# Alternating two feature products with the first hop, another order in the head, and a row broadcast through DRAM

**Profile.** The page is one execution under the profiler, slowest core; times in us unless marked ns, Lnnn a source line. Parts: engine busy times, 40 slices in busy tenths (PEclk is TensorE's granted clock), DMA queues, the critical chain, the costliest instruction groups (busy, mean ns, idle before and its releaser), DMA issues.

```text
span 369.3 us, 6838 instructions
## 1 busy us (share of the span) xinstructions
PE 342.3 (93%) x2396; PEld 317.9 (86%) x2396; DVE 276.4 (75%) x731; ACT 220.5 (60%) x483; POOL 246.1 (67%) x265
## 2 busy tenths in 40 slices
PE   8269799999999999999999999999999999999990
PEld 6157789898989999898989999898989999898980
DVE  0566669788787969688787969688787969586782
ACT  1328663657677565657677565657677565647531
POOL 2304877686968677786968687786968686746621
PEclk9669999999999999999999999999999999999996
DMA  7999892766839494856848494856744364030222
GB/s 179 191 207 195 125 173 57 131 118 126 142 103 128 115 170 116 142 108 132 132 106 130 110 171 115 145 103 141 126 115 71 104 115 115 2 96 19 57 56 60
DMA packets 87506, 43.84 MB, mean 119 GB/s; under 512 B 37261, under 2 KB 87184, under 8 KB 87472
## 3 DMA queue, kind: packets, MB, share of 16 engines
q1 hardware_dynamic: 86688, 42.48, 60.9%
q10 hardware_dynamic: 704, 0.79, 0.9%
q0 software_dynamic: 80, 0.13, 0.2%
HBM read 35.00 MB, written 8.39 MB: 117 GB/s over the span
## 4 chain that ended last, share of the span: by engine, by line
DVE 56%; ACT 26%; issue 7%; SPq 4%; POOL 2%; PE 2%; DMA 1%; DVEq 0%; POOLq 0%; ACTq 0%
DVE alpha L582 9%; DVE y L618 8%; DVE at L557 7%; DVE h L608 7%; DVE g L595 6%; DVE stats L625 6%; DVE xw L568 6%; ACT alpha_high L458 5%; ACT expo L454 5%; ACT g_high L440 5%; ACT xw L441 5%; ACT expo L448 3%; ACT g_high L464 3%; DVE g_low L574 2%; DVE inv_sum L593 2%
## 5 line engine op out<-in xcount | busy, mean ns | idle before, releaser
L774 POOL TENSOR_TENSOR alpha_low<-alpha,alpha_high 128x512 fp32r<-128x512 f32 x64 | 84.3, 1338 | 19.4 <-ACT alpha_high L458 19.4
L319 PE MATMUL feat_ps<-w_high,xt_high 128*128 128x258 f32 (+1 forms) x256 | 88.7, 346 | 7.3 <-DVE w_low L713 7.3
L321 PE MATMUL feat_ps<-w_high,xt_low 128*128 128x258 f32 (+1 forms) x256 | 88.4, 345 | 0.0
L320 PE MATMUL feat_ps<-w_low,xt_high 128*128 128x258 f32 (+1 forms) x256 | 88.2, 344 | 0.0
L448 ACT ACTIVATE expo<-si_ps,xw 128x512 f32<-128x512 f32 x64 | 43.5, 682 | 62.5 <-PE si_ps L339 62.5
L354 PE MATMUL hop_ps<-g_high,alpha_high 128*128 128x258 f32 x256 | 74.4, 291 | 2.7 <-POOL alpha_low L774 2.7
L356 PE MATMUL hop_ps<-g_high,alpha_low 128*128 128x258 f32 x256 | 72.4, 283 | 0.0
L355 PE MATMUL hop_ps<-g_low,alpha_high 128*128 128x256 f32 x256 | 72.0, 281 | 0.0
L574 DVE TENSOR_TENSOR g_low<-feat_ps,g_high 128x256 fp32r<-128x256 f32 x64 | 27.2, 425 | 56.8 <-ACT xw L441 56.8
L458 ACT CAST alpha_high<-alpha 128x512 fp32r<-128x512 f32 x64 | 40.4, 634 | 46.0 <-DVE alpha L582 44.9
L369 PE MATMUL hop_ps<-g_high,alpha_high 128*128 128x256 f32 x240 | 67.4, 281 | 0.2 <-DVE h L608 0.2
(11 more groups left out here) (69 smaller groups left out, 666.1 us busy)
## 6 DMA issues: line engine op xcount, KB each, us to landing
a_blk<-in_adj_dram SPq DMA_DIRECT2D x64, 256.0 KB, 5.3
x_blk<-in_x_dram SPq DMA_DIRECT2D x64, 128.0 KB, 4.5
x_res<-in_x_dram SPq DMA_DIRECT2D x64, 128.0 KB, 2.7
out_dram<-y SPq DMA_DIRECT2D x60, 128.0 KB, 2.3
w_raw<-in_L_gnn_Wk_dram SPq DMA_DIRECT2D x2, 256.0 KB, 9.2
wv_sb<-in_L_gnn_Wv_dram ACTq DMA_DIRECT2D x1, 256.0 KB, 3.9
aw_row<-in_L_gnn_aw_dram ACTq DMA_DIRECT2D x1, 256.0 KB, 5.8
w_raw<-in_L_gnn_Wk_dram ACTq DMA_DIRECT2D x1, 256.0 KB, 7.3
```

The source lines that it names most:

```text
L319: pe.matmul(ps, xh, w_high[:, dt, c0:c1], start=(dt == 0), stop=False)
L320: pe.matmul(ps, xh, w_low[:, dt, c0:c1], start=False, stop=False)
L321: mm = pe.matmul(ps, xl, w_high[:, dt, c0:c1], start=False, stop=(dt == DT - 1))
L774: pool.tensor_tensor(alpha_low[:, n.slot, j, :], alpha[:, j, :], alpha_high[:, n.slot, j, :].bitcast(F32), ALU.subtract).then_inc(alpha_sp ...
```

**Timings so far.**

| | before |
|---|---|
| median of the runs | 374.21 us |
| the profiled execution's own time | 371.39 us |
| its span | 369.3 us |
| TensorE busy | 342.3 us (93%) |
| VectorE busy | 276.4 us (75%) |
| ScalarE busy | 220.5 us (60%) |
| GpSimd busy | 246.1 us (67%) |

**Reference program.**

```
Xw = X @ Wv + bv
sj = Xw @ aw[:d, 0]
si = Xw @ aw[d:, 0]
e = leaky_relu(sj[:, None, :] + si[:, :, None] + ab[0], negative_slope=0.2)
alpha_matrix = A * exp(e)
transition = alpha_matrix / (sum(alpha_matrix, axis=-1, keepdims=True) + 1e-12)
H = 0; Xk = X
for k in range(3):
    H = H + Xk @ Wk[k] + bk[k]
    Xk = einsum('bij,bjd->bid', transition, Xk)
out = layernorm(X + relu(H))
```

**Change tried.** In the steady iterations, `features_b` of m alternates with the tiles of `hop1` of b, `features_a` of n goes two tiles ahead of `hop2` and two between its tiles, and the orders of VectorE, ScalarE and GpSimd follow. From the fourth batch on, si is copied to a column tile, stored to DRAM (16 bytes a partition), loaded back with a broadcast to all partitions, and read by `leaky` with a step of four elements; the first three batches keep the transposes. `xt_high`, `xt_low` and `xw0` get three slots, alpha is made in place in `expo`, and `alpha_made`, `alpha_split` and `xt_split` are semaphores by tile. In the head `features_a` comes first, its weights are asked for first, x of the second batch is asked for ahead of the first adjacency, and `hop1` of the first batch goes source by source over three banks. At the end the last stores are four bigger ones, from two queues, in place of eight from one.

```diff
@@ SP: loads, si through DRAM, last stores
+            def spread_si(m):
+                sp.wait_ge(si_gathered, m.at - SPREAD_BY_PE + 1)
+                sp.dma_start(si_d[m.slot].rearrange("(p t) -> p t", t=NT), si_col[:, :]).then_inc(si_written, 16)
+                sp.wait_ge(si_written, 16 * (m.at - SPREAD_BY_PE + 1))
+                sp.wait_ge(leaky_done, NT * m.at)
+                sp.dma_start(si_row[:, :], si_d[m.slot].partition_broadcast(P)).then_inc(si_loaded, 16)
...
             load_x(batch(0))
-            for c, k in enumerate((2, 1)):
-                sp.dma_start(w_raw[:, :, c * D:(c + 1) * D], wk_d[k]).then_inc(wa_loaded, 16)
+            load_x(batch(1))
             load_a(batch(0))
-            load_x(batch(1))
...
-            for t in range(EARLY, NT):
-                sp.wait_ge(last_normalised, t - EARLY + 1)
-                for q in range(NQ):
-                    sp.dma_start(out_d[LAST.at, q][:, t],
-                                 y[q * Q:(q + 1) * Q, LAST.slot, t]).then_inc(stored[LAST.slot], 16)
+            sp.wait_ge(last_normalised, NT - EARLY)
+            for q in range(NQ // 2):
+                sp.dma_start(out_d[LAST.at, q][:, EARLY:],
+                             y[q * Q:(q + 1) * Q, LAST.slot, EARLY:]).then_inc(stored[LAST.slot], 16)
@@ PE
+            def first_iteration(b, n, m):
+                for j in range(NT):
+                    for t in range(HOP_BANKS):
+                        hop1(b, t, (j,))
+                    if j == 1:
+                        spread_si(n)
+                hop1(b, NT - 1)
+                for t in range(NT):
+                    features_a(n, t, b=n)
+                for t in range(NT):
+                    hop2(b, t)
+                    features_b(m, t, a=n)
+                spread_si(m)
             def iteration(b, n=None, m=None):
-                hop1(b, 0)
-                if n:
-                    spread_si(n)
-                hop1(b, 1)
-                hop1(b, 2)
-                hop1(b, 3)
-                if n:
-                    for t in range(NT):
-                        features_a(n, t)
+                last_a = b if n and not m else None
+                for t in range(NT):
+                    hop1(b, t)
+                    if m:
+                        if b == SECOND:
+                            features_b(m, t, b=n)
+                        else:
+                            features_b(m, t, a=b)
+                if n:
+                    features_a(n, 0, a=last_a, b=m)
+                    features_a(n, 1, a=last_a, b=m)
...
-                for t in range(2 if b == LAST else 0, NT):
-                    hop2(b, t)
-                    if m:
-                        features_b(m, t)
+                else:
+                    hop2(b, 0)
+                    features_a(n, 2, a=last_a, b=m)
+                    hop2(b, 1)
+                    features_a(n, 3, a=last_a, b=m)
+                hop2(b, 2)
+                hop2(b, 3)
...
+            pe.wait_ge(wa_split, DT)
+            for t in range(NT):
+                features_a(FIRST, t)
             pe.wait_ge(w0_split, 1)
             pe.wait_ge(folded_split, 1)
             for t in range(NT):
-                features_b(FIRST, t)
+                features_b(FIRST, t, a=FIRST)
+            features_b(SECOND, 0, b=FIRST)
             pe.wait_ge(ident_made, 1)
-            pe.wait_ge(wa_split, 1)
             spread_si(FIRST)
-            for t in range(NT):
-                features_a(FIRST, t)
-            for t in range(NT):
-                features_b(SECOND, t)
+            for t in range(1, NT):
+                features_b(SECOND, t, b=FIRST)
@@ ACT
+                    si = si_row[:, :].rearrange("p (m t) -> p t m", t=NT)
+                after(act, alpha_split[j], n.at)
+                act.activation(expo[:, j, :], si, ACT.Prelu, bias=xw0[:, slot3(n), j, SJ:SJ + 1],
                                alpha=SLOPE).then_inc(leaky_done, 1)
+            def gather_si(m):
+                act.wait_ge(xw0_kept, xw0_count(m, NT - 1))
+                act.copy(si_col[:, :], xw0[:, slot3(m), :, SI]).then_inc(si_gathered, 1)
...
+                if n:
+                    high_g2(n, 0)
+                if m and m.at >= SPREAD_BY_PE:
+                    gather_si(m)
+                if n:
+                    high_alpha(n, 2)
+                    high_g2(n, 1)
                 if x:
                     high_x(x, 0)
+                if n:
+                    high_alpha(n, 3)
+                    high_g2(n, 2)
+                if x:
                     high_x(x, 1)
+                if n:
+                    high_g2(n, 3)
...
+            for c, k in enumerate((2, 1)):
+                act.dma_start(w_raw[:, :, c * D:(c + 1) * D], wk_d[k]).then_inc(wa_loaded, 16)
             act.dma_start(wv_sb[:, :, :], wv_d).then_inc(wv_loaded, 16)
...
+            act.wait_ge(last_normalised, NT - EARLY)
+            for q in range(NQ // 2, NQ):
+                act.dma_start(out_d[LAST.at, q][:, EARLY:],
+                              y[q * Q:(q + 1) * Q, LAST.slot, EARLY:]).then_inc(stored[LAST.slot], 16)
@@ DVE
+            def leave_batch(b, t):
+                leave_hop2(b, t)
+                add_residual(b, t)
+                measure(b, t)
+
+            def iteration(b, n, m=None, x=None):
+                turn_adj(n, 0)
+                for t in range(NT):
+                    leave_hop1(b, t)
+                    if m:
+                        keep_xw0(m, t)
+                    if t + 1 < NT:
+                        turn_adj(n, t + 1)
+                make_alpha(n, 2)
+                low_g2(n, 0)
+                if x:
+                    turn_x(x, 0)
+                low_g2(n, 1)
+                leave_batch(b, 0)
+                make_alpha(n, 3)
+                low_g2(n, 2)
+                leave_batch(b, 1)
+                if x:
+                    turn_x(x, 1)
+                low_g2(n, 3)
+                leave_batch(b, 2)
+                leave_hop2(b, 3)
+                add_residual(b, 3)
...
@@ POOL
             def iteration(b, n=None, x=None, last=None):
+                if n:
+                    make_alpha(n, 0)
+                if b != LAST:
+                    low_g1(b, 0)
                 if last:
                     inverse_std(last)
                     mean_shift(last)
-                if b != LAST:
-                    for t in range(NT):
-                        low_g1(b, t)
-                if n:
-                    make_alpha(n, 2)
+                if n:
+                    make_alpha(n, 1)
+                    low_g1(b, 1)
+                    low_g1(b, 2)
                     low_alpha(n, 0)
-                    make_alpha(n, 3)
+                    low_g1(b, 3)
                     low_alpha(n, 1)
                     low_alpha(n, 2)
                     low_alpha(n, 3)
```

More of the change, by code:

```diff
@@ L143, in gnn_resnorm @@
         folded_split = sem("folded_split")
-        wa_high_made = sem("wa_high_made")
+        wa_high_made = [sem(f"wa_high_made{dt}") for dt in range(DT)]
         wa_split = sem("wa_split")
@@ L152, in gnn_resnorm @@
         xt_high_made = sem("xt_high_made")
-        xt_split = sem("xt_split")
+        xt_split = [sem(f"xt_split{dt}") for dt in range(DT)]
         adj_turned = sem("adj_turned")
@@ L210, in hop2_left, with xw0_count, g2_count, slot3 @@
             return HOP_TILES * b.at + NT + t + 1
[L212 to L229, removed]
+        def xw0_count(n, t):
+            return NT * n.at + t + 1
+        def g2_count(n, t):
+            return NT * n.at + t + 1
+        def slot3(n):
+            return n.at % AHEAD
         def next_to(b, step):
@@ L273, in _ @@
             load_x(batch(0))
-            for c, k in enumerate((2, 1)):
-                sp.dma_start(w_raw[:, :, c * D:(c + 1) * D], wk_d[k]).then_inc(wa_loaded, 16)
+            load_x(batch(1))
             load_a(batch(0))
-            load_x(batch(1))
+            sp.wait_ge(xt_turned, DT)
+            load_x(batch(2))
             load_res(batch(0))
             load_a(batch(1))
-            load_res(batch(1))
-            sp.wait_ge(xt_turned, DT)
-            load_x(batch(2))
+            sp.wait_ge(xt_turned, DT * 2)
+            load_x(batch(3))
             sp.wait_ge(adj_turned, NT)
             load_a(batch(2))
-            for b in range(2):
-                sp.wait_ge(xt_turned, DT * (b + 2))
-                load_x(batch(b + 3))
+            load_res(batch(1))
+            sp.wait_ge(xt_turned, DT * 3)
+            load_x(batch(4))
             for b in range(B):
@@ L290, in _ @@
                     next_a(batch(b))
+                if b:
+                    store(batch(b - 1))
+                if b and b + 2 < B:
+                    spread_si(batch(b + 2))
                 if b + 5 < B:
                     next_x(batch(b))
-                if b:
-                    store(batch(b - 1))
                 if b + 2 < B:
```

(83 more changed lines are left out.)

224 lines of the change are left out of this document (116 added, 108 removed).

**Estimate beforehand.** The prediction took TensorE to bound the steady part. From 374.2 us it subtracted 3 us for the steady part, 5 us for the head and 2.5 us for the tail, giving 363.7 us; it predicted 364 us, range 357 to 371 us.

**Outcome.** Run time went up by 8.2%.

The changed kernel takes 405.17 us (median of four runs, 403.25 to 406.28) against 374.07 us for the kernel before (four runs; the time above is that of three of them), a ratio of 1.0818 with a 95% interval of 1.078 to 1.0856. The forecast was 364 us.

The account below looks back on a forecast made before the run.

Parts of the forecast that it names:

- TensorE bounds the steady part: Steady part: TensorE sets the pace, busy 21.84 of 22 us, about 20.75 us a batch.
- the transposes are worth some 7 us: Steady part: removed transposes cost 0.41 us of TensorE and 0.16 us of waiting a batch; thirteen save about 7 us.
- hop1 would wait for the last low part of g2: Head of hop1: TensorE waits some 0.5 us a batch, as 7.5 us of VectorE and ScalarE work exceeds 7.06 us.
- a gain of 3 us: Steady part: what remains of the transposes' saving after hop1's waits, including the last batches, which turn no x.
- Where the chain begins: Between hop2's first tile and hop1: about 7.5 us of VectorE and ScalarE work, counted from VectorE leaving that tile.
- What the links cost: Same stretch: leaving 1.35, alpha 0.9, rounding and copy 1.15, low part and leaving 1.7, x 0.7, 1.15, last 0.4 us.
- The 1.35 us for leaving a tile of hop2: First term of the 7.5 us before hop1: VectorE leaves hop2's first tile in 1.35 us.
- The head, 5 us earlier: Kernel start: first hop no longer waits for alphas and hop1 goes source by source, gaining 5 us.
- The tail, 2.5 us: Kernel end: eight store issues in a row taking 3.81 us become two in each of two queues, gaining about 2.5 us.
- The strongest way to the other side: Each batch: VectorE and ScalarE take over 1.5 us longer than TensorE's cover, giving about 377 us; slower overall had chance 0.08.

**Why the prediction was wrong.**

The main cause: in the changed kernel the program orders of VectorE and ScalarE close a loop of 23.4 us a batch, and TensorE, which set the pace before with 20.7 us, waits for it 1.4 to 2.95 us at the head of hop1 in twelve of the sixteen batches. Eleven batches, from the third one's hop1 to the fourteenth one's, took 259.8 us in place of 227.9: the longer loop makes 29 of these 32 us, and a lower TensorE clock in some of them (0.84 granted over 150 to 172 us) goes with the rest. The loop is shown by cuts at different places, each of which shortened the time of 405.2 us: an exchange of two neighbours (the last low part of g2, the product that hop1 applies alpha to, ahead of the turn of x) gave 386.5 us; h, VectorE's tile between the two steps that leave hop2, in PSUM in place of SBUF 389.8 us; the row of si read without a step (the nodes then in another order) 395.3 us. With features_a ahead of hop2, si spread by TensorE's transposes, and the normalisations back behind ScalarE's copies of g2, TensorE had no wait left in the steady part and the kernel took 365.7 us.

- **That TensorE bounds the steady part, and that the transposes are worth some 7 us if nothing else sets the pace.** Right as a condition, and the condition failed. Transposes put back into the changed kernel made it faster (394.4 us), since they fell into TensorE's waits and ScalarE then read from PSUM.
- **That hop1 would wait for the last low part of g2.** Right: that is the wait in the trace. The prediction said 0.5 us a batch, from a chain of 7.5 us against 7.06 us of TensorE's work, and kept a gain of 3 us. The trace has 2.95 us in a batch, from 9.9 us (118.5 to 128.4 us) against 7.0, and a loss of 31 us. This is the term that failed: 1.5 us of the difference is a late start of the chain, and 0.9 us its links.
- **Where the chain begins.** I let it begin when TensorE ends hop2's first tile, with VectorE and ScalarE free. In the trace that tile ended at about 118.5 us and VectorE left it at 120.04 us, because it had waited for ScalarE's copies of g2; ScalarE had been busy without a gap from 109.51 us, when VectorE, itself late from the batch before, gave it the first tile of g1. A late end thus makes a late start, and the loop closes without TensorE. The normalisations, some 2 us, had been moved into that stretch of ScalarE. Taken out of the changed kernel alone they gave 6 us: the late start was gone, but the way from hop2's first tile to the last low part still took 9.1 us. Where features_a stood ahead of hop2, with transposes, they gave 22 us (387.8 to 365.7 us).
- **What the links cost.** The chain has no term for `leaky`, ScalarE's read of the row of si. The step made it 1232 ns where it takes 680 from PSUM, and two of the four reads of a batch lie in ScalarE's stretch without a gap, where they make the start late. Without the step the kernel took 395.3 us, so the step is 10 us of the 31; the transfer itself was in time. The 1.35 us for leaving a tile of hop2 hold the residual step, the one that adds x, at its short length; one a batch took 1.48 us in place of 0.43 while GpSimd ran. With h in PSUM it took 0.42 us and the kernel 389.8 us.
- **The head, 5 us earlier.** Hop1 of the first batch did start earlier, at 31.96 us in place of 35.83, though it still waited 2.83 us for GpSimd's low part of an alpha. But that of the second began at 58.65 us, where the trace before has 59.63 us (and 62.68 us in another profile with the same head), and that of the third 1.7 us later than before. In the first batch TensorE waits 3.90 us for VectorE's last tile of xw0 (X times Wk[0]) ahead of the third batch's transposes. In the kernel of 365.7 us, moving these transposes behind the first tile of the next hop1 gave 4.5 us.
- **The tail, 2.5 us.** Right: with the last stores alone changed, the kernel before took 1.75 us less (0.9 to 2.7 us).
- **The strongest way to the other side.** It named this chain, over 1.5 us longer than TensorE's work, and put 377 us on it. The mechanism was the one that came; its size was 28 us short, since the chain was priced as a stretch and not as a loop, and its links without the step and without the longer residual step.

The orders can be had without the loss. With features_a and hop2 still alternating and si's row through DRAM kept, but with the exchange, the normalisations behind the copies of g2, and h in PSUM, the kernel took 369.2 us. The best was 361.1 us, 3.5% faster than before; it keeps the change's last stores, features_b between the tiles of hop1 and most of its head, and undoes the row through DRAM, the alternation of features_a with hop2, and the early normalisations.

**What to carry to other kernels.**

When a change interleaves stages, don't price the chain behind one wait only: follow each helper engine's program order from that wait round to the same wait of the next batch, and compare the length of that circle with the bottleneck engine's work. An engine that is busy for two thirds of the time can still set the period if its order makes it wait for a second one that waits for it. Work taken off the bottleneck was worth nothing here until that circle was shorter, and an exchange of two neighbours in the helpers' orders was worth 19 us.

**What the runs showed of the hardware.**

- A ScalarE activation of 128x512 took 680 ns from PSUM, 716 ns from a contiguous row in SBUF and 1232 ns on average from the same row with a step of 16 bytes. The Trainium skill's page "SBUF — State Buffer", under "Door 1: The DMA port swizzle", says that consecutive accesses within one 16-byte line run at full rate and each access that crosses to a new line costs extra; here every element is in a line of its own, and the trace agrees.
- VectorE's residual step, with two operands in SBUF, took 1.48 us in place of 0.43 when a GpSimd instruction of 512 columns with both inputs in SBUF had started just before it. In the changed kernel's trace all 18 such steps that began with over 0.2 us of one still to run ended 0.28 us after it. With one operand in PSUM 16 steps began like that, and each took 0.42 us. The profile shows this as a longer instruction, not as a wait. The same page of the Trainium skill, under "SBUF: two separate sides", has it that of a VectorE instruction with two SBUF inputs and a GpSimd instruction that reads SBUF the one that starts first gets a shared pair of ports until it ends, and the other is blocked; the trace agrees.
- A store of 2 KB to DRAM took 8.9 us to land in pieces of 4 bytes and 3.5 to 3.7 us in pieces of 16 (medians of 13).
- After the wait of 2.95 us that ended at 151.86 us TensorE's clock was at its lower level of 1.2 GHz for a while (hop1's matmuls 0.21 us apart in place of 0.12; 0.84 granted over 150 to 172 us), and that period was 24.3 us. After equal waits, ending at 105.08 and 128.47 us, it kept 2.4 GHz. So the lower clock goes with about 0.9 us more in some periods; the waits are the main loss.
